# Eight column pieces for each half of the Hadamard butterflies of W2 on GpSimd

## The chip, the cores and the metric

The kernel runs on one core of a Trainium2 chip. The metric is the device time of one execution in microseconds (us), as the median of several runs. The core's engines run their own instruction streams side by side and meet only at semaphores: TensorE (PE, with its weight loads PEld), VectorE (DVE), ScalarE (ACT), GpSimd (POOL), and SyncE (SP), which issues most DMAs.

## The reference

The program is a decoder of two layers on x of shape (4, 256, 256), that is 1024 rows of 256. Each layer adds an attention, a cross attention and a feed-forward part to x, each followed by a layer norm. Only two neighbouring parts of the first layer matter here: the cross attention, and the feed-forward part that takes W1 (1024x256), W2 (256x1024) and W3 (1024x256).

```python
x = _layernorm(x + _L0_xattn_ref(x, ctx_2048, ctx_2048), axis=-1)
x = _layernorm(x + _L0_ffn_ref(x, L0_ffn_W1, L0_ffn_W2, L0_ffn_W3), axis=-1)
```

The feed-forward part is a gated layer, silu(W1 x) times (W3 x), then a fast Walsh-Hadamard transform of length 1024, normalised by 1/sqrt(1024), and W2. The kernel transforms W2 once instead of every hidden row, which is the same product. A transform of length 1024 is three butterfly steps over eight blocks of 128 and a 128x128 Hadamard matrix within a block.

## The kernel before

All tensors lie in one SBUF allocation named `arena`, PSUM is `psum`. The order of work on every engine is written out by hand: for each engine a function per stage, called one after the other, with semaphores between the engines.

**The cross attention of layer 0** (`cross1` on PE, ACT and DVE; about 282 to 387 us of the span). It runs over 16 units `u`, two per tile of 128 rows, and each unit has two halves, `odd`. For a unit, PE makes scores (L759), DVE takes the row maxima (L1846) and scales them (L1849), ACT takes the exponentials (L1395), DVE takes a reciprocal (L1859) and multiplies the two 128x256 probability blocks of the half by it (L1863, a pair of `tensor_scalar` for each half). PE turns them (L770), ACT copies them out (L1406), PE multiplies with the context (L782). After each second unit DVE adds the result to a tile of x (L1868), takes its mean and variance (L1665, L1667), and one unit later applies the norm (`apply_norm`, L1671). DVE runs these in program order:

```python
for u in range(2 * NT):
    if u + 1 < 2 * NT:
        bias(u + 1)
        normalise(u + 1)
    ...
    if u % 2 == 0 and u >= 2:
        add(u // 2 - 1)
    if u % 2 == 1 and u >= 3:
        apply_norm(2, u // 2 - 1)
```

**What GpSimd does beside it.** The reciprocal square root of the variance of each tile is made by `rstd_tile` on GpSimd: nine small instructions (L2268 to L2276) that begin when DVE's L1667 has signalled, and that DVE's L1671 waits for. Between them `swiglu` on GpSimd makes the butterflies of W2, for the stage that follows. There are three rounds, with blocks of 1, 2 and 4 times 256 columns, from buffer `fw2` to `fw2b` and back, and each round is one addition (L2392) and one subtraction (L2393) of 128x1024. The rounds stand between `rstd_tile(2, 2)`, `(2, 3)`, `(2, 4)` and `(2, 5)`. Each instruction adds one to the semaphore `bf_ready`; the next round waits for the count 2n. PE waits for the count 6 before the Hadamard matmuls of W2 (L812), and these wait for the end of the cross attention too.

After its butterflies and the last `rstd_tile`, GpSimd makes rotation angles for a much later stage.

Of the kernel before, what the change touches and what calls it, by code (L numbers as in the profile page):

```python
# [14 lines left out]
ALU = mybir.AluOpType  # L15
# [3 lines left out]
P = 128  # L19
B, L, D = 4, 256, 256  # L20
# [18 lines left out]
NFB = FF // P  # L39
# [155 lines left out]
def decoder(nc: bass.Bass, dram, out: bass.AP):  # L195
    with ExitStack() as ctx:
        def sem(name):
            return ctx.enter_context(nc.semaphore(name))
# [241 lines left out]
        S = {n: sem(n) for n in SEMAPHORES.split()}  # L440
# [1812 lines left out]
        def _(pool):  # L2253
# [3 lines left out]
            def step(instruction):  # L2257

                pool_steps[0] += 1
                instruction.then_inc(S["pool_step"], 1)  # L2260
                pool.wait_ge(S["pool_step"], pool_steps[0])
# [26 lines left out]
            def angles():  # L2288

                x_, k_, c_ = ANG[:, 0, :, :], ANG[:, 1, :, :], ANG[:, 2, :, :]  # L2290
                for t in range(B * KT):
                    step(pool.tensor_scalar(x_[:, t, :], attn["inv_freq"], pos_f[:, t:t + 1], None, ALU.mult))

                step(pool.tensor_scalar(k_, x_, float(1 / (2 * np.pi)), ROUND, ALU.mult, ALU.add))
                step(pool.tensor_scalar(k_, k_, ROUND, None, ALU.subtract))
                for part in (TURN_HI, TURN_LO):
                    step(pool.tensor_scalar(c_, k_, part, None, ALU.mult))
                    step(pool.tensor_tensor(x_, x_, c_, ALU.subtract))

                step(pool.tensor_scalar(c_, x_, float(np.pi / 2), None, ALU.add))  # L2300
                step(pool.tensor_scalar(k_, c_, float(np.pi), -float(2 * np.pi), ALU.is_gt, ALU.mult))
                step(pool.tensor_tensor(c_, c_, k_, ALU.add))
                pool.tensor_scalar(c_, c_, PI_MAX, -PI_MAX, ALU.min, ALU.max).then_inc(S["ang_ready"], 1)
                pool.tensor_scalar(x_, x_, PI_MAX, -PI_MAX, ALU.min, ALU.max).then_inc(S["ang_ready"], 1)

            def tables(b, part):

                def table(dst_cos, dst_sin, w, w_swap, t0, n):
                    halves = "p t (i f) -> p t i f"
                    at = KT * b + t0  # L2310
                    step(pool.tensor_tensor(dst_cos.rearrange(halves, i=2),
                                            w.rearrange("p (i f) -> p i f", i=2).unsqueeze(1).broadcast_to([P, n, 2, ROPE]),
                                            SINES[:, 2, at:at + n, :].unsqueeze(2).broadcast_to([P, n, 2, ROPE]), ALU.mult))
                    return pool.tensor_tensor(dst_sin.rearrange(halves, i=2),
                                              w_swap.rearrange("p (i f) -> p i f", i=2).unsqueeze(1).broadcast_to([P, n, 2, ROPE]),
                                              SINES[:, 0:2, at:at + n, :].rearrange("p i t f -> p t i f"), ALU.mult)

                if part == 0:
                    pool.wait_ge(S["sines_ready"], 3)
                    last = table(KCOS[:, 0:2, :], KSIN[:, 0:2, :], attn["k_w"], attn["k_w_swap"], 0, CTXT_TILES)  # L2320
                else:
                    step(table(KCOS[:, 2:, :], KSIN[:, 2:, :], attn["k_w"], attn["k_w_swap"], CTXT_TILES, KT - CTXT_TILES))
                    last = table(QCOS, QSIN, attn["q_w"], attn["q_w_swap"], CTXT_TILES, 2)
                last.then_inc(S["table_ready"], 1)

            def rstd_tile(k, i):

                pool.wait_ge(S["ln_var"], {2: 4, 5: NT + 4}[k] + i + 1)
                inverse_root(rstd[:, i:i + 1], mv[:, i, 1:2], 1.0, LN_EPS).then_inc(S["ln_rstd"], 1)
# [50 lines left out]
            def swiglu():  # L2380


                for i in range(3):
                    rstd_tile(2, i)
                pool.wait_ge(ld["ffn"], 16)
                for n, (src, dst) in enumerate(((fw2, fw2b), (fw2b, fw2), (fw2, fw2b))):
                    h = 1 << n
                    a = src.rearrange("p (g i h) d -> p g i (h d)", i=2, h=h)
                    o = dst.rearrange("p (g i h) d -> p g i (h d)", i=2, h=h)
                    if n > 0:  # L2390
                        pool.wait_ge(S["bf_ready"], 2 * n)
                    pool.tensor_tensor(o[:, :, 0, :], a[:, :, 0, :], a[:, :, 1, :], ALU.add).then_inc(S["bf_ready"], 1)  # L2392
                    pool.tensor_tensor(o[:, :, 1, :], a[:, :, 0, :], a[:, :, 1, :], ALU.subtract).then_inc(S["bf_ready"], 1)  # L2393
                    rstd_tile(2, 3 + n)
                for i in range(6, NT):
                    rstd_tile(2, i)
                pool.wait_ge(ld["pos"], 16)
                step(pool.tensor_copy(pos_f, pos_i[:, :]))
                pool.wait_ge(ld["attn"], 16)
                angles()  # L2400
                tables(0, 0)
                tables(0, 1)
# [85 lines left out]
            mamba()  # L2488
            cross1()
            swiglu()  # L2490
            ttt()
            cross2()
# [78 lines left out]
```

## Time and profile before

| what | value |
| --- | --- |
| median of 3 runs | 1164.31 us (1162.86 to 1164.93) |
| profiled execution, its time | 1170.42 us |
| its span, first to last instruction | 1168.6 us |
| mean granted TensorE clock over the span | 0.934 of full speed |
| PE, DVE, ACT, POOL busy | 87%, 64%, 54%, 45% of the span |

The profiled execution is one run with the profiler on. Its span is what the trace's times count in; its own time is 1.8 us above the span. An engine's busy share counts an instruction from its first to its last moment in the profile, also while it stands still, so a busy engine is not always a working one.

### The profile page before, as it was taken

How to read it: one execution, taken by the hardware profiler on the slowest of the kernel's cores; microseconds unless marked ns; L12 is line 12 of the kernel's file. 1: busy time of each engine (PE TensorE's matmuls, PEld its weight loads, DVE VectorE, ACT ScalarE, POOL GpSimd, SP SyncE). 2: the span in 40 equal slices, each digit the busy share in tenths (PEclk: the TensorE clock that was granted, in tenths of full speed). 3: DMA queues.
4: the chain of work that ended last, by engine and by line, in shares of the span. 5: the costliest groups of instructions: out<-in, count | busy, mean ns of one | idle time of the engine just before them, and what ended most of it. 6: DMA issues, size and time to landing. Idle time of an engine off the chain costs nothing.

```text
span 1168.6 us, 14649 instructions
## 1 busy us (share of the span) xinstructions
PE 1012.4 (87%) x4522; PEld 665.7 (57%) x4522; DVE 742.1 (64%) x1696; ACT 627.7 (54%) x1595; POOL 531.0 (45%) x749
## 2 busy tenths in 40 slices
PE   7889868797877899888899999989998999898890
PEld 2446555675543346644366666666666666664780
DVE  3689889887688222788477657765775567535334
ACT  5768878974454411234567546754665466510341
POOL 2988798864144751032424142434253423025352
PEclk9769888988998999998999999999999999998895
DMA  3132322222595000100000000000000000004983
GB/s 115 39 135 82 111 77 64 86 74 62 205 290 163 1 1 0 34 1 1 1 1 1 1 1 1 1 1 1 1 1 1 1 1 1 1 1 140 299 266 108
DMA packets 36764, 69.10 MB, mean 59 GB/s; under 512 B 3848, under 2 KB 21260, under 8 KB 35920
## 3 DMA queue, kind: packets, MB, share of 16 engines
q1 hardware_dynamic: 33856, 63.43, 17.1%
q0 software_dynamic: 2256, 4.21, 1.0%
q8 instruction: 37, 0.61, 0.2%
q10 hardware_dynamic: 576, 0.52, 0.1%
q14 instruction: 39, 0.32, 0.1%
HBM read 58.69 MB, written 17.72 MB: 65 GB/s over the span
## 4 chain that ended last, share of the span: by engine, by line
PE 39%; DVE 18%; ACT 7%; POOL 7%; issue 6%; DMA 2%; SPq 0%; ACTq 0%; POOLq 0%; DVEq 0%
PE psum L1097 6%; PE psum L1073 5%; PE psum L825 5%; PE psum L999 4%; PE psum L965 4%; PE psum L1172 2%; DVE arena L2047 2%; PE psum L1086 2%; PE psum L833 2%; ACT arena L1395 2%; DVE arena L2058 2%; DVE arena L1863 2%; POOL rows_of L2468 1%; DVE arena L2049 1%; PE psum L1180 1%
## 5 line engine op out<-in xcount | busy, mean ns | idle before, releaser
L2370 POOL TENSOR_TENSOR arena<-arena 128x1024 f32<-128x1024 f32 x64 | 155.1, 2443 | 37.8 <-PE psum L630 26.5
L2419 POOL TENSOR_TENSOR arena<-arena 128x512 f32<-128x512 f32 x48 | 53.6, 1116 | 235.6 <-DVE arena L2026 235.1
L1097 PE MATMUL psum<-arena 128*128 128x256 f32 x512 | 122.2, 380 | 5.7 <-ACT arena L1587 5.7
L1073 PE MATMUL psum<-arena 128*128 128x512 f32 x256 | 122.2, 599 | 5.2 <-ACT arena L1529 3.0
L2047 DVE TENSOR_REDUCE arena<-psum 128x1 f32<-128x512 f32 x128 | 87.8, 686 | 53.9 <-PE psum L1073 53.7
L1097 PEld LDWEIGHTS psum<-arena 128*128 128x128 f32 x512 | 96.2, 189 | 45.1 <-issue 26.9
L1587 ACT ACTIVATE arena<-psum 128x512 f32<-128x512 f32 x128 | 74.2, 598 | 65.4 <-PE psum L1086 63.8
L1818 DVE TENSOR_TENSOR_SCAN arena<-arena,psum 128x1024 f32<-128x1024 f32 x39 | 88.2, 2276 | 24.4 <-PE psum L650 20.1
L1571 ACT ACTIVATE arena<-psum,arena 128x512 f32<-128x512 f32 x128 | 98.5, 781 | 0.0
L1086 PE MATMUL psum<-arena 128*128 128x128 f32 x512 | 75.4, 278 | 12.9 <-DVE arena L2058 7.8
L2020 DVE TENSOR_TENSOR arena<-arena 128x512 f32<-128x512 f32 x48 | 33.3, 694 | 73.1 <-issue 28.7
L1086 PEld LDWEIGHTS psum<-arena 128*128 128x128 f32 x512 | 58.1, 141 | 36.6 <-DVE arena L2058 19.7
L965 PE MATMUL psum<-arena 128*128 128x512 f32 x168 | 78.8, 592 | 0.0
L630 PE MATMUL psum<-arena 128*128 128x128 f32 x512 | 74.8, 300 | 4.4 <-POOL arena L2370 4.3
L630 PEld LDWEIGHTS psum<-arena 128*128 128x128 f32 x512 | 66.6, 157 | 18.6 <-issue 11.2
L1333 ACT ACTIVATE arena<-arena 128x256 f32<-128x256 f32 x156 | 66.1, 495 | 4.8 <-PE psum L650 4.8
L2058 DVE TENSOR_SCALAR arena<-arena 128x512 f32<-128x512 f32 x128 | 65.6, 513 | 4.5
L1494 ACT ACTIVATE arena<-psum 128x512 f32<-128x512 f32 x42 | 25.1, 598 | 79.5 <-PE psum L965 73.8
L1073 PEld LDWEIGHTS psum<-arena 128*128 128x128 f32 x256 | 43.9, 192 | 39.5 <-issue 35.7
L1818 DVE TENSOR_TENSOR_SCAN arena<-psum,arena 128x1024 f32<-128x1024 f32 x25 | 57.2, 2290 | 5.6 <-POOL arena L2370 2.1
L999 PE MATMUL psum<-arena 128*128 128x256 f32 x256 | 59.6, 387 | 0.5 <-ACT arena L1220 0.5
L1513 ACT ACTIVATE arena<-arena 128x128 f32<-128x128 f32 x192 | 57.0, 309 | 0.7
(297 smaller groups left out, 2156.5 us busy)
## 6 DMA issues: line engine op xcount, KB each, us to landing
arena<-bc_rows SPq DMA_DIRECT2D x64, 256.0 KB, 3.2
arena<-experts_of SPq DMA_DIRECT2D x31, 384.0 KB, 4.1
experts_of<-in_moe SPq DMA_DIRECT2D x3, 2048.0 KB, 23.2
arena<-in_attn SPq DMA_DIRECT2D x1, 5408.0 KB, 23.9
rows_of<-arena SPq DMA_DIRECT2D x1, 3983.5 KB, 41.5
arena<-in_ffn SPq DMA_DIRECT2D x1, 3136.0 KB, 10.6
arena<-in_in SPq DMA_DIRECT2D x4, 512.0 KB, 5.4
arena<-in_ctx SPq DMA_DIRECT2D x1, 2048.0 KB, 9.6
```

What stands on the lines that cost most here:

```text
L630: mm = pe.matmul(y_at(j, t), HC[:, it % 3, j * HALF + t * P:j * HALF + (t + 1) * P], ident, start=False, stop=(st == NS - 1), is_transpose ...
L965: mm = pe.matmul(bank(7 if n >= EARLY else 6 + (n + (b > 0)) % 2), src[:, k, i * P:(i + 1) * P], w[:, k, lo:lo + 512], start=(k == 0), sto ...
L999: mm = pe.matmul(psum[:, m + 2 * (b == B), 0:D], AT[:, h, m * P:(m + 1) * P], woT[:, h, :], start=(h == 0), stop=(h == QH - 1))
L1073: mm = pe.matmul(bank(2 * (h % 2) + m), QTR[:, h, m * P:(m + 1) * P], KTR[:, h // 4, :], start=True, stop=True)
L1086: mm = pe.transpose(psum[:, 4 + m, kt * P:(kt + 1) * P], PR5[:, h % 2, m, kt * P:(kt + 1) * P], ident)
L1097: mm = pe.matmul(psum[:, 6, 0:L], v[:, (h // 4) * HD:(h // 4 + 1) * HD], PT5[:, kt, :], start=(kt == 0), stop=(kt == KT - 1))
L1571: act.activation(PR5[:, h % 2, m, :], bank(2 * (h % 2) + m), ACT.Exp, scale=q_rs[:, c:c + 1], bias=nbias[:, g % 4:g % 4 + 1], accum_out=ps ...
L1587: act.activation(PT5[:, :, m * P:(m + 1) * P], bank(4 + m).rearrange("p (k n) -> p k n", k=KT), ACT.Copy).then_inc(S["pt5_copied"], 1)
L1818: dve.tensor_tensor_scan(H[:, it % 3, :], decay, term, 0.0, ALU.mult, ALU.add).then_inc(S["h_ready"], 1)
L2047: step(dve.tensor_reduce(nmax[:, g % 4:g % 4 + 1], bank(2 * (h % 2) + m), AX.X, ALU.max, negate=True))
L2058: dve.tensor_scalar(PR5[:, h % 2, m, :], PR5[:, h % 2, m, :], rinv[:, g % 4:g % 4 + 1], None, ALU.mult)\
L2370: pool.tensor_tensor(HC[:, it % 3, :].rearrange("p (m t) -> p m t", m=2), H[:, it % 3, :].rearrange("p (m t) -> p m t", m=2), CB[:, it % 4 ...
```

## The change

Each addition and each subtraction of 128x1024 is written as eight instructions of 128x128 over the same operands. Nothing else is touched: the arithmetic, the order, the buffers and the counts of `bf_ready` stay, and only the last piece of eight carries the semaphore update. Six instructions become 48.

```diff
-                    pool.tensor_tensor(o[:, :, 0, :], a[:, :, 0, :], a[:, :, 1, :], ALU.add).then_inc(S["bf_ready"], 1)
-                    pool.tensor_tensor(o[:, :, 1, :], a[:, :, 0, :], a[:, :, 1, :], ALU.subtract).then_inc(S["bf_ready"], 1)
+                    for i, op in ((0, ALU.add), (1, ALU.subtract)):
+                        for g in range(NFB // (2 * h)):
+                            for c in range(0, h * D, P):
+                                piece = pool.tensor_tensor(o[:, g, i, c:c + P], a[:, g, 0, c:c + P], a[:, g, 1, c:c + P], op)
+                        piece.then_inc(S["bf_ready"], 1)
```

## Rows read from the trace of the kernel before

**Rows 1.** The page's head.
```profile
span 1168.6 us, 14649 instructions
```

**Rows 2.** Busy time by stretch: one with a butterfly round, one without.
```profile
core 0: us, PE busy (x) PEld busy (x) DVE busy (x) ACT busy (x) POOL busy (x), PEclk, DMA share, GB/s
332.70:346.40 13.70, 9.05 (x48) 4.59 (x46) 11.65 (x26) 5.82 (x20) 7.15 (x11) 0.88 1.10 233
...
373.60:383.10 9.50, 7.88 (x45) 4.14 (x44) 7.43 (x25) 5.82 (x20) 2.49 (x9) 1.00 0.00 0
```

**Rows 3.** The chain that ended last: start, us, what.
```profile
336.24 4.70 DVE arena L1863 x2
```

**Rows 4.** Timeline of the first round, GpSimd and VectorE instruction by instruction.
```profile
336.09 2.35 POOL L2392 TENSOR_TENSOR arena<-arena 128x1024 f32<-128x1024 f32 x1
336.24 2.35 DVE L1863 TENSOR_SCALAR arena<-arena 128x256 f32<-128x256 f32 x1
338.40 2.39 POOL L2393 TENSOR_TENSOR arena<-arena 128x1024 f32<-128x1024 f32 x1
338.51 2.43 DVE L1863 TENSOR_SCALAR arena<-arena 128x256 f32<-128x256 f32 x1
340.86 0.40 DVE L1671 TENSOR_SCALAR arena<-arena 128x256 f32<-128x256 f32 x1
```

**Rows 5.** GpSimd's timeline: first and last instructions of `rstd_tile`, and the last butterfly.
```profile
346.47 0.19 POOL L2268 TENSOR_SCALAR arena<-arena 128x1 f32<-128x1 f32 x1 [5.69 <-DVE arena L1667]
...
349.48 0.27 POOL L2276 TENSOR_SCALAR arena<-arena 128x1 f32<-128x1 f32 x1
...
360.08 0.19 POOL L2268 TENSOR_SCALAR arena<-arena 128x1 f32<-128x1 f32 x1 [5.68 <-DVE arena L1667]
...
365.62 2.40 POOL L2393 TENSOR_TENSOR arena<-arena 128x1024 f32<-128x1024 f32 x1
373.70 0.19 POOL L2268 TENSOR_SCALAR arena<-arena 128x1 f32<-128x1 f32 x1 [5.68 <-DVE arena L1667]
...
376.70 0.27 POOL L2276 TENSOR_SCALAR arena<-arena 128x1 f32<-128x1 f32 x1
383.22 0.19 POOL L2268 TENSOR_SCALAR arena<-arena 128x1 f32<-128x1 f32 x1 [6.25 <-DVE arena L1667]
```

**Rows 6.** VectorE's timeline of a tile, from the last round's end.
```profile
368.09 0.40 DVE L1671 TENSOR_SCALAR arena<-arena 128x256 f32<-128x256 f32 x1
...
370.58 0.62 DVE L1863 TENSOR_SCALAR arena<-arena 128x256 f32<-128x256 f32 x2
...
373.42 0.18 DVE L1667 BATCH_NORM_AGGREGATE arena<-arena 128x2 f32<-128x6 f32 x1
...
377.60 0.41 DVE L1671 TENSOR_SCALAR arena<-arena 128x256 f32<-128x256 f32 x1
```

**Rows 7.** GpSimd's timeline of two-input instructions of 128x256.
```profile
452.85 0.73 POOL L2311 TENSOR_TENSOR arena<-arena 128x256 f32<-128x256 f32 x1 [26.98 <-ACT arena L1419]
453.65 0.73 POOL L2314 TENSOR_TENSOR arena<-arena 128x256 f32<-128x256 f32 x1
454.34 0.73 POOL L2311 TENSOR_TENSOR arena<-arena 128x256 f32<-128x256 f32 x1
```

**Rows 8.** Timeline of the first stage, GpSimd and VectorE.
```profile
38.80 1.26 POOL L2339 TENSOR_TENSOR arena<-arena 128x512 f32<-128x512 f32 x1
38.95 2.20 DVE L1767 TENSOR_TENSOR arena<-arena 128x1024 f32<-128x1024 f32 x1
40.04 2.54 POOL L2338 TENSOR_SCALAR arena<-arena 128x512 f32<-128x512 f32 x1
```

**Rows 9.** Timeline late in the span, sixteen short copies on GpSimd.
```profile
1041.62 5.62 POOL L2462 COPY arena<-arena 128x256 f32<-128x256 f32 x16
...
1043.95 0.62 DVE L1671 TENSOR_SCALAR arena<-arena 128x256 f32<-128x256 f32 x1
```

**Rows 10.** Single lines: durations in ns (min/median/max), first and last start.
```profile
L1671 DVE TENSOR_SCALAR arena<-arena x44: 402/407/624, 282.4 to 1163.6; 128x256 f32<-128x256 f32 x44
...
L2338 POOL TENSOR_SCALAR arena<-arena x12: 1564/1568/2537, 20.6 to 56.0; 128x512 f32<-128x512 f32 x12
```

**Rows 11.** PE's timeline, the Hadamard matmuls.
```profile
387.26 3.71 PE L812 MATMUL psum<-arena 128*128 128x512 f32 x8 [1.58 <-DVE arena L1868]
```

## The prediction and its working

> **What bounds the kernel now.** The page gives a span of 1168.6 us [rows 1]. I read the page first, then the chain that ended last around the butterflies, then the timelines of GpSimd and VectorE there, and last the places elsewhere in the trace where short GpSimd instructions meet VectorE.
>
> In the chain the cross attention of layer 0 runs through VectorE and ScalarE, and one piece stands out: a pair of L1863 that takes 4.70 us [rows 3], where the same pair takes 0.62 us in a stretch without butterflies [rows 6]. There are three such pairs in the chain, alike, one for each round. Instruction by instruction the reason is plain [rows 4]: the addition on GpSimd runs from 336.09 to 338.44, and the first L1863, begun at 336.24, ends at 338.59. The subtraction runs from 338.40 to 340.79, and the second L1863, begun at 338.51, ends at 340.94. Each ends 0.15 us after a GpSimd instruction. So VectorE stands still while a butterfly holds what both need, gets one instruction in at the boundary between the two, and stands still again.
>
> The whole stall is on the path. `rstd_tile` begins once per tile, and its beginnings are 13.61 us apart with a round between them (346.47 to 360.08) and 9.52 us without (373.70 to 383.22) [rows 5]. The difference, 4.09 us, is the pair's 4.70 less 0.62, that is 4.08. Three rounds cost 12.3 us, and that is all that can be won. PE's granted clock is 0.88 in a stretch with a round and 1.00 in one without [rows 2]; PE has nothing to do while VectorE waits. As the difference of the periods is the stall alone, that lower clock costs the path nothing, and I count nothing for its return.
>
> **The change part by part.** The six large instructions go, 48 small ones come. No wait and no semaphore count changes.
>
> *What the pieces cost GpSimd.* Pitch, from one start to the next without a wait between, is 0.69 us for 256 columns (453.65 to 454.34) [rows 7] and 2.31 us for 1024 (336.09 to 338.40) [rows 4]. The slope is (2.31 - 0.69) / 768 = 2.11 ns a column, so 128 columns take 0.69 - 0.27 = 0.42 us, and a round of sixteen 6.7 us instead of 4.7. Lower bound: no cost per instruction, 2.31 / 8 = 0.29 us, a round of 4.6. Upper bound: the pitch with a wait between, 0.80 us for 256 columns (452.85 to 453.65) [rows 7], less 0.27, is 0.53 us, a round of 8.5. I take 0.42, since the pieces wait for nothing in between, as the pair with 0.69 does not.
>
> The spans would give another price: 0.73 us at 256 columns [rows 7] and 2.35 at 1024 [rows 4] make 0.46 for 128, a round of 7.4. The Trainium skill, "Perfetto Trace Analysis", section on the per-instruction lifecycle, says that a GpSimd span in a profile is unreliable and that start-to-start spacing is the measure; by the spans GpSimd's cycle, below, would be 11.0 us and the forecast 1 us longer. Here the starts overlap the ends by 0.04 us [rows 4], which agrees with the rule.
>
> *GpSimd's cycle for a tile.* `rstd_tile` takes 3.28 us (346.47 to 349.75) [rows 5], a round 6.7, and each VectorE instruction that slips in delays the next piece by some 0.05 us, estimated from the subtraction's 2.39 against the addition's 2.35 [rows 4]. With seven of these that is 3.28 + 6.72 + 0.35 = 10.35 us.
>
> *What the pieces cost VectorE.* A stalled instruction now waits for the rest of one piece, not of 1024 columns. Between a round's start and the next L1667 there are three pairs of L1863 and one L1671, seven instructions that might wait: the stalled pair, then L1671 at 368.09, then two pairs, the first at 370.58, before L1667 at 373.42 [rows 6]. Before, the later two pairs fell behind the round's end; now they fall into it. The nearest row for one of them is an L1671 beside sixteen copies of 128x256 on GpSimd, which follow each other every 5.62 / 16 = 0.35 us [rows 9]: it took 0.62 us where the median is 0.41 [rows 10], so it waited 0.21. I take 0.20 for the first of a pair. The second finds the next piece in hand, and comes a pitch and 0.05 us after the first, 0.47 instead of 0.31 (half of the pair's 0.62): 0.16 more. L1671 behind a pair takes 0.47 instead of 0.41: 0.06 more. Sum: 3 x 0.36 + 0.06 = 1.14 us a round. Bounds: nothing, where all fall into gaps, and 7 x 0.47 = 3.3 us, where each waits a full pitch. The other VectorE instructions there read PSUM or a few columns; I count them at nothing.
>
> *The sum.* VectorE's tile becomes 9.52 + 1.14 = 10.66 us, just longer than GpSimd's 10.35, so GpSimd stays hidden. Also, `rstd_tile` may be late by 0.6 us at no cost, since it ends at 376.97 [rows 5] and L1671 comes at 377.60 [rows 6]. Against 13.61 this wins 2.95 us a round, 8.8 us in three. Nothing behind takes it back: PE's Hadamard matmuls of W2 begin at 387.26, released by VectorE's L1868, not by the butterflies [rows 11], which end at 368.02 [rows 5], 19 us before; the longer rounds use 6 us of that cover at most. If it were gone, each later microsecond would count in full.
>
> The profiled execution's span of 1168.6 would become 1159.8. The profiled run is 6.1 us above the median of the plain runs, and the gain is a difference within one stage, so I take it from the median: 1164.3 - 8.8 = 1155.5 us.
>
> **The rivals.**
>
> *VectorE gets no turn between pieces (slower).* In the old code every GpSimd instruction updates a semaphore; in the new, seven of eight do not, and no row shows such a train. If GpSimd's pieces ran into each other so that VectorE found no gap before the end of a group of eight, each pair would take 16 x 0.42 = 6.7 us instead of 4.7: 2.0 us more, three times, 1170.3 us. It decides if the pair takes more than 4.7 us. The Trainium skill, "GPSIMD Engine Reference", section on instruction dispatch, says that a GpSimd core starts the next instruction when its own share is done, with no barrier between the cores; by that rule, if some core always holds what VectorE needs, the time is the 1170.3 just given. Against it: the subtraction starts 0.04 us before the addition ends and VectorE still gets in [rows 4]; an L1671 among sixteen copies waited 0.21 us and not the 3.3 that were left of them [rows 9, 10]; and L1767 of VectorE, begun behind L2339 at 38.95, ran at its end of 40.06 and finished at 41.15, while GpSimd's next, issued at 40.04, took 2.54 us [rows 8] against a median of 1.57 [rows 10]: at a boundary VectorE has the first turn.
>
> *GpSimd becomes the bound.* At 0.53 us a piece its cycle is 3.28 + 8.5 + 0.35 = 12.1 us, L1671 waits for a late `rstd_tile`, and the gain is 1.5 us a round: 1159.8 us. For it: GpSimd's margin above is only 0.3 us beside the 0.6 that `rstd_tile` may be late. Against: the pitch without a wait.
>
> *No gain.* At 0.62 us a piece (3.28 + 16 x 0.62 + 0.35 = 13.6) or with full waits on VectorE beside a late `rstd_tile`, the time stays at 1164. The nearest rows are all below that price.
>
> **How the numbers follow.** Chances: the forecast 0.70, GpSimd as the bound 0.12, no gain 0.08, no turn for VectorE 0.10. If VectorE waited for nothing and pieces cost in proportion, 12.3 us would be won: 1152.0, the low end. Full waits of VectorE alone give 3 x (4.09 - 3.3) = 2.4 us: 1161.9, the high end, which takes in the second rival. That leaves no gain and the slower rival out, 0.18. A change of 0.2%, 2.3 us, is about what a measurement can tell from none. The forecast, the second rival and their bounds are faster by more: 0.82. Within it: 0.08. Slower: 0.10.
>
> **What would show it.** In the trace after: 48 pieces with starts 0.42 us apart; the three pairs of L1863 at about 1 us instead of 4.70, with the later pairs in a round also near 1 us; beginnings of `rstd_tile` about 10.7 us apart in the three rounds, and the wait of its L2268 for L1667 shrunk from 5.7 us to under 1; PE's clock in the stage nearer to 1.00. The prediction is wrong if a pair lasts until a group of eight has ended, if the starts are more than 0.46 us apart so that L1671 waits for GpSimd, or if the stage is shorter and a later one longer by as much.

## The result, and the profile after

The changed kernel takes 1153.2 us (median of 6 runs, 1150.48 to 1156.46) against 1164.86 for the kernel before beside it. The ratio is 0.9888 with a 95% interval of 0.9863 to 0.9913, that is 13.0 us less (10.1 to 16.0). Forecast were 8.8 us less.

The page's head of the changed kernel, to be held against [rows 1]: 42 more instructions, and 14.0 us less in this one execution.

```profile
span 1154.6 us, 14691 instructions
```

VectorE's timeline in the second round of the changed kernel, beside [rows 4, 6] (start, duration in us; in brackets the idle time ahead and what ended it):

```profile
341.56 0.62 DVE L1863 TENSOR_SCALAR arena<-arena 128x256 f32<-128x256 f32 x2
342.76 0.17 DVE L1859 RECIPROCAL arena<-arena 128x2 f32<-128x2 f32 x1 [0.58 <-ACT arena L1395]
342.96 1.10 DVE L1863 TENSOR_SCALAR arena<-arena 128x256 f32<-128x256 f32 x2
343.98 0.54 DVE L1671 TENSOR_SCALAR arena<-arena 128x256 f32<-128x256 f32 x1
...
346.61 0.91 DVE L1863 TENSOR_SCALAR arena<-arena 128x256 f32<-128x256 f32 x2
347.81 0.17 DVE L1859 RECIPROCAL arena<-arena 128x2 f32<-128x2 f32 x1 [0.28 <-ACT arena L1395]
348.01 0.86 DVE L1863 TENSOR_SCALAR arena<-arena 128x256 f32<-128x256 f32 x2
...
349.23 0.43 DVE L1665 BATCH_NORM_STATS2 arena<-arena 128x6 f32<-128x256 f32 x1
```

The stalled pair takes 1.10 us (0.92 in the first round) where it took 4.70; L1671 and the two later pairs now meet pieces too. The reader should compare the two L1859 lines. Each stands behind a first pair of its unit. Behind an undisturbed pair (0.62) VectorE waits 0.58 us for ScalarE; behind a pair that took 0.91, it waits 0.28 us. The 0.29 us that the pair lost are taken out of a wait that was there anyway.

GpSimd's timeline in the changed kernel, beside [rows 5] (first instruction of `rstd_tile`, and the trains of pieces):

```profile
332.61 7.03 POOL L2395 TENSOR_TENSOR arena<-arena 128x128 f32<-128x128 f32 x16
339.73 0.19 POOL L2268 TENSOR_SCALAR arena<-arena 128x1 f32<-128x1 f32 x1
...
342.99 7.02 POOL L2395 TENSOR_TENSOR arena<-arena 128x128 f32<-128x128 f32 x16
350.10 0.19 POOL L2268 TENSOR_SCALAR arena<-arena 128x1 f32<-128x1 f32 x1
...
353.37 7.04 POOL L2395 TENSOR_TENSOR arena<-arena 128x128 f32<-128x128 f32 x16
360.49 0.19 POOL L2268 TENSOR_SCALAR arena<-arena 128x1 f32<-128x1 f32 x1
```

A train of sixteen takes 7.03 us, 0.44 us a piece. The beginnings of `rstd_tile` are 10.37 us apart instead of 13.61, and L2268 no longer waits for L1667. In that stretch PE's granted clock is 1.00 of full speed (2.4 GHz) where it was 0.88 [rows 2]:

```profile
core 0: us, PE busy (x) PEld busy (x) DVE busy (x) ACT busy (x) POOL busy (x), PEclk, DMA share, GB/s
339.73:350.10 10.37, 8.38 (x50) 4.51 (x49) 8.58 (x25) 5.81 (x20) 9.50 (x25) 1.00 1.09 300
```

**A measure that repeats.** Nine times in the stage GpSimd begins `rstd_tile` or its four-column form. From the second beginning to the ninth is 387.97 - 312.53 = 75.44 us in the kernel before and 374.60 - 309.06 = 65.54 in the changed one: 9.9 us less. "Stage" below is this time. It repeats within 0.04 us between executions of one kernel, while the timed medians move by some us. The two profiled executions above, 14.0 us apart in their spans, differ by 3.5 us ahead of the second beginning, in code that the change does not touch, by 9.9 in the stage and by 0.6 behind it. The table has all kernels; "gain" is against the kernel before, the timed one from the ratio and its interval.

| kernel | stage, us | gain in the stage, us | gain by the timed ratio, us |
| --- | --- | --- | --- |
| before; once more (e1) | 75.44; 75.40 | 0 | -1.0 (-4.2 to 2.2) |
| changed | 65.54 | 9.9 | 13.0 (10.1 to 16.0) |
| changed, once more (e2) | 65.55 | 9.9 | 11.9 (7.8 to 16.0) |
| changed, third time (e11) | 65.57 | 9.9 | 9.9 (6.8 to 13.1) |
| update on each piece (e3) | 65.55 | 9.9 | 11.8 (6.8 to 16.7) |
| no butterflies (e4) | 63.12 | 12.3 | 14.3 (10.1 to 18.5) |
| pieces of 512 columns (e5) | 72.86 | 2.6 | 0.2 (-2.8 to 3.3) |
| pieces of 256 columns (e6) | 68.43 | 7.0 | 9.0 (6.0 to 11.9) |
| pieces of 64 columns (e7) | 72.73 | 2.7 | -2.9 (-5.8 to 0.0) |
| wait after each piece (e8) | 69.85 | 5.6 | 4.8 (2.3 to 7.2) |
| 128 columns, spread (e9) | 64.39 | 11.0 | 11.2 (7.8 to 14.6) |
| 64 columns, spread (e10) | 63.72 | 11.7 | 8.6 (5.4 to 12.0) |

### The profile page after: what moved, and what is told of

It is laid out like the page before. It is cut to its first block, busy times and chain, and to the rows that moved or that the text cites. A ratio compares the mean times of both kernels' runs of the same rounds, so it can differ in the third digit from the quotient of the medians.

```text
span 1154.6 us, 14691 instructions
## 1 busy us (share of the span) xinstructions
PE 1003.1 (87%) x4522; PEld 660.7 (57%) x4522; DVE 732.8 (63%) x1696; ACT 627.0 (54%) x1595; POOL 537.4 (47%) x791
## 4 chain that ended last, share of the span: by engine, by line
PE 42%; DVE 17%; ACT 10%; issue 7%; POOL 7%; DMA 4%; SPq 0%; POOLq 0%; ACTq 0%; DVEq 0%
PE psum L1097 6%; PE psum L1073 5%; PE psum L999 5%; PE psum L825 5%; PE psum L965 5%; DMA rows_to<-arena 3%; DVE arena L2047 2%; PE psum L1086 2%; PE psum L833 2%; DVE arena L2058 2%; PE psum L630 2%; ACT arena L1395 2%; ACT arena L1333 2%; PE psum L650 1%; POOL rows_of L2471 1%
## 5 line engine op out<-in xcount | busy, mean ns | idle before, releaser
L1587 ACT ACTIVATE arena<-psum 128x512 f32<-128x512 f32 x128 | 74.1, 598 | 65.5 <-PE psum L1086 63.8
L2020 DVE TENSOR_TENSOR arena<-arena 128x512 f32<-128x512 f32 x48 | 33.2, 693 | 73.9 <-issue 28.7
L630 PEld LDWEIGHTS psum<-arena 128*128 128x128 f32 x512 | 67.2, 158 | 19.2 <-POOL arena L2370 10.1
```

The source lines that it names most:

```text
L630: mm = pe.matmul(y_at(j, t), HC[:, it % 3, j * HALF + t * P:j * HALF + (t + 1) * P], ident, start=False, stop=(st == NS - 1), is_transpose ...
```

## The experiments

**The kernel before, once more (e1).** No edit.

> The kernel before, unchanged, run once more beside itself. If the measured 13 us are all the change's, both sets agree within 1 us, and the profile has its first rstd_tile of the three rounds (the third L2268 of single columns in the stage) at 332.9 us as before, not 3.5 us earlier as in the changed kernel. If part of the 13 us is drift between executions ahead of the stage, that start moves by some us between two executions of this one kernel, and so does the time.

Measured: 1165.65 us, ratio 1.0009 (0.9981 to 1.0036), and the third single-column `rstd_tile` of the stage at 328.24 us, where the first execution had 332.86. So two executions of one kernel reach the first round 4.6 us apart, in code that the change does not touch. Over the eleven profiles whose code ahead of the first round is the same it lies between 324.5 and 333.2 us. Of the 4.6 us, 1.6 arise in a stretch that the last section shows; the other 3.0 lie ahead of that stretch, and their cause is not shown. The timed ratio of a kernel therefore holds several us that are not the change's.

**The changed kernel, twice more (e2, e11).** No edit.

> The changed kernel once more. If the gain is what the three tiles lost, 3 x (13.61 - 10.37) = 9.7 us and nothing else, the ratio comes out near 0.9915 (1154.5 us). If something beyond the stage gains too, it stays at 0.989 (1151.5 us).

> The changed kernel a third time, beside the two above. If the gain is that of the stage, 9.9 us, the ratio is near 0.9915; if the 2 us that the first two comparisons showed beyond it belong to the change, it is near 0.9895 again, and the first rstd_tile of the rounds starts below 330 us again.

Measured: 1153.4 us, ratio 0.9898 (0.9863 to 0.9933), and 1156.1 us, ratio 0.9915 (0.9888 to 0.9942). The stage is 65.55 and 65.57 us. The third comparison gives what the stage gives, 9.9 us; the first two give 2 to 3 us more, and the second's interval still holds 9.9. What comes after the stage (from the ninth beginning to the end) is 780.6 and 779.6 us in the two profiles of the kernel before and 780.0, 779.0 and 781.8 in the three of the changed one: a scatter of 2.8 us, and no gain or loss to be seen in it.

**An update on every piece (e3).**

```diff
-                                piece = pool.tensor_tensor(...)
-                        piece.then_inc(S["bf_ready"], 1)
+                                pool.tensor_tensor(...).then_inc(S["bf_ready"], 1)
```

with 16n and 48 as the counts waited for.

> Every one of the 48 pieces updates the semaphore, as every GpSimd instruction of the old code does. If a boundary between instructions lets VectorE in whether or not it carries an update, the tile period stays 10.4 us and the time equals that of the changed kernel within 1 us. If the trains without updates were handed over less often or more cheaply, the period moves by more than 0.3 us a round, 1 us in three.

Measured: 1154.71 us, ratio 0.9899 (0.9857 to 0.9942); the stage is 65.55 us and the tile period 10.35 to 10.39, as in the changed kernel. The time is 1.3 us above that of the changed kernel beside it, inside the scatter. Whether a piece updates a semaphore makes no difference to VectorE's turn. The rival in which VectorE finds no gap in a train without updates had fallen with the changed kernel's own trace, where a pair takes 1.10 us and not 6.7.

**No butterflies (e4).** The three rounds and PE's wait for them are taken out, and the matmuls of L812 read W2 as loaded.

> The three rounds are left out; PE transforms W2 within its blocks of 128 only, so the output lacks the butterflies. This is the ceiling. If the stage alone counts, the tile period is 9.5 us in every tile and the time is 12.3 us below the kernel before, about 2.6 us below the changed kernel. If the stalls cost something beyond their tiles, it is more than 14 us below.

Measured: 1151.66 us, ratio 0.9877 (0.9841 to 0.9913); tile periods of 9.43 to 9.59 us, stage 63.12. The ceiling in the stage is 12.3 us as worked out, and the changed kernel reaches 9.9 of it. By time the gain is 14.3 us (10.1 to 18.5), which does not decide whether the stalls cost something beyond their tiles; the tiles behind the rounds are no shorter than before.

**Wider pieces (e5, e6).** Pieces of 512 and of 256 columns, the width `w` in place of `P` (two rows of 256 where a piece is wider than a block).

> Two pieces of 512 columns for each half. If VectorE gets one instruction in at each boundary and loses the rest of the piece in hand (pitch 0.15 + 512 x 2.11 ns = 1.23 us), the stalled pair takes about 2.5 us, the L1671 behind it about 1.3, the round ends before the next pair, and the tile period is 12.4 us: 3.6 us below the kernel before. If GpSimd's own cycle set the period of the changed kernel, this one with a shorter cycle (3.3 + 4.9 us) would have a shorter period than 10.4 us.

> Four pieces of 256 columns for each half, pitch 0.69 us, a round 5.5 us. By VectorE's waits: first pair 1.5 us, L1671 0.75, the second pair somewhat later, part of it taken up where VectorE waits for ScalarE anyway, the third pair free; period 10.9 us, 8 us below the kernel before and 1.5 to 2 above the changed one. If GpSimd's cycle set the period, it would fall to 9.5 to 9.6 us and the time below the changed kernel's.

Measured: 1167.25 us, ratio 0.9998 (0.9972 to 1.0024), stage 72.86; and 1158.11 us, ratio 0.9923 (0.9898 to 0.9949), stage 68.43. The periods are 12.75 us (12.4 expected) and 11.28 (10.9 expected). VectorE's timeline in the first round of the kernel with 512 columns:

```profile
336.60 2.54 DVE L1863 TENSOR_SCALAR arena<-arena 128x256 f32<-128x256 f32 x2
339.06 1.36 DVE L1671 TENSOR_SCALAR arena<-arena 128x256 f32<-128x256 f32 x1
340.34 0.68 DVE L1846 TENSOR_REDUCE arena<-psum 128x2 f32<-128x512 f32 x1
341.05 0.52 DVE L1849 TENSOR_SCALAR arena<-arena 128x2 f32<-128x2 f32 x1
```

and in the second round of the kernel with 256:

```profile
343.57 1.46 DVE L1863 TENSOR_SCALAR arena<-arena 128x256 f32<-128x256 f32 x2
344.95 0.82 DVE L1671 TENSOR_SCALAR arena<-arena 128x256 f32<-128x256 f32 x1
345.69 0.68 DVE L1846 TENSOR_REDUCE arena<-psum 128x2 f32<-128x512 f32 x1
346.40 0.66 DVE L1849 TENSOR_SCALAR arena<-arena 128x2 f32<-128x2 f32 x1
346.98 0.68 DVE L1846 TENSOR_REDUCE arena<-psum 128x2 f32<-128x512 f32 x1
347.69 0.74 DVE L1849 TENSOR_SCALAR arena<-arena 128x2 f32<-128x2 f32 x1
```

The pair and L1671 take what the rest of a piece in hand costs at each width: three instructions of VectorE use up three boundaries. L1846, which reads PSUM, is at 0.66 to 0.69 us in all kernels. L1849 is what the expectation missed: it works on two columns, 0.17 us alone, and stands still for a piece like the others. With that the two periods are explained. The shorter GpSimd cycle of both kernels did not shorten the period. That alone says only that VectorE's waits set it here; for the changed kernel the row that decides is L1671, which waits for GpSimd's L2276 in none of the three rounds.

**Narrower pieces (e7).** Pieces of 64 columns.

> Sixteen pieces of 64 columns for each half, pitch 0.15 + 64 x 2.11 ns = 0.285 us, a round 9.1 us. VectorE's waits are smaller still, but GpSimd's cycle is 3.3 + 9.1 + 0.4 = 12.8 us and becomes the bound: L1671 waits for rstd_tile, the period is 12.5 to 12.8 us, the gain 2.5 to 3.5 us. If small pieces cost nothing beyond their columns, the round stays at 6.7 us and the period at 10.2.

Measured: 1169.12 us, ratio 1.0025 (1.0000 to 1.0050), stage 72.73, periods 12.65 to 12.85 us. Line L1671 of this kernel (durations in ns, and what its engine waited for ahead of it: us, times):

```profile
L1671 DVE TENSOR_SCALAR arena<-arena x44: 401/407/608, 278.2 to 1157.5; 128x256 f32<-128x256 f32 x44
its engine sat idle before it (us, times) until:
  POOL arena L2276: 18.1, 7
```

and its GpSimd in the second round:

```profile
340.77 9.42 POOL L2397 TENSOR_TENSOR arena<-arena 128x64 f32<-128x64 f32 x32
```

In the changed kernel L1671 waits for L2276 10.0 us in 4 times, before its rounds or behind them; here it is 18.1 us in 7, three more, one for each round. A piece of 64 costs 9.42 / 32 = 0.29 us, so the fixed part of a piece is paid twice as often and GpSimd is the bound. In time this kernel lost 5.6 us more than its stage shows, and why is not shown; the last section looks at its one profile.

**A wait after each piece (e8).**

```diff
-                                piece = pool.tensor_tensor(...)
+                                step(pool.tensor_tensor(...))
```

The last piece of eight keeps its update of `bf_ready` and has no wait.

> The pieces of 128 columns, but GpSimd waits for each to end before the next. Pitch 0.42 + 0.11 = 0.53 us, a round 8.5, GpSimd's cycle 12.1 us: GpSimd is the bound, L1671 waits for a late rstd_tile, the gain falls to about 4.5 to 5 us. VectorE's pairs are no longer than in the changed kernel (0.85 to 1.1 us). If VectorE's waits and not GpSimd's cycle set the period here too, it stays near 10.4 us.

Measured: 1161.53 us, ratio 0.9959 (0.9938 to 0.9980), stage 69.85, periods 11.73 to 11.88. A train takes 8.4 us, 0.53 a piece, and L1671 waits for GpSimd in the rounds:

```profile
351.59 0.53 DVE L1671 TENSOR_SCALAR arena<-arena 128x256 f32<-128x256 f32 x1 [1.25 <-POOL arena L2276]
```

This is the rival in which GpSimd becomes the bound, at the price it named (0.53 us a piece) and with about its gain (4.5 us forecast for it; 5.6 in the stage, 4.8 by time).

**The pieces spread over six tiles (e9 with 128 columns, e10 with 64).** Half a round per tile, begun when L1671 of that tile is done. Shown is a part of the edit.

```diff
+                        pool.wait_ge(S["x_ready"], NT + 2 * n + i + 1)
                         for g in range(NFB // (2 * h)):
...
                         piece.then_inc(S["bf_ready"], 1)
-                    rstd_tile(2, 3 + n)
+                        rstd_tile(2, 2 * n + i + 1)
```

> The same 48 pieces of 128 columns, but one half of a round per tile: GpSimd starts the eight pieces of a half when VectorE's L1671 of a tile is done, in the six tiles 0 to 5. If a piece costs only where it meets an instruction of VectorE that is on the path, the pair and the L1671 at a round's start (0.62 us a round) cost nothing more, the tile period falls from 10.4 to 9.6 to 9.8 us, and the stage from the third rstd_tile to the last is 43.5 to 44 us against 45.2 in the changed kernel: 1.2 to 1.7 us below it. If the cost goes by the number of pieces wherever they stand, it stays at 45.2 us in all tiles together.

> As before with pieces of 64 columns: a half takes 4.7 us instead of 3.5, which a tile now has room for (3.3 + 1 + 4.7 us under 9.5). If each meeting costs the rest of a piece, meetings cost 0.29 us at most and the stage is 43 to 43.5 us. If more and shorter pieces only meet VectorE more often, it is no better than with 128.

Measured: 1154.74 us, ratio 0.9904 (0.9875 to 0.9933), stage 64.39; and 1158.27 us, ratio 0.9926 (0.9897 to 0.9954), stage 63.72. From the third single-column `rstd_tile` on they take 43.64 and 43.25 us against 45.2, as expected (the whole stage wins less, as the first halves now lie in tiles ahead of that). VectorE in a tile of the kernel with 128 columns:

```profile
342.99 0.62 DVE L1863 TENSOR_SCALAR arena<-arena 128x256 f32<-128x256 f32 x2
343.52 0.41 DVE L1671 TENSOR_SCALAR arena<-arena 128x256 f32<-128x256 f32 x1
343.84 0.68 DVE L1846 TENSOR_REDUCE arena<-psum 128x2 f32<-128x512 f32 x1
344.56 0.35 DVE L1849 TENSOR_SCALAR arena<-arena 128x2 f32<-128x2 f32 x1
...
346.20 0.96 DVE L1863 TENSOR_SCALAR arena<-arena 128x256 f32<-128x256 f32 x2
```

The first pair and L1671 are at their undisturbed lengths; what remains is an L1849 and a pair whose loss ScalarE's wait takes up. The place of a piece counts, not only its width. In the stage both beat the changed kernel, by 1.15 and 1.8 us. By time they can't be told from it: 1154.74 and 1158.27 us beside 1156.1 in the same comparison.

## Why the prediction was right or wrong

**What bounds the stage: right.** VectorE stood still for a whole 1024 columns, twice a round, and 12.3 us were to be won. The kernel without butterflies shows 12.3 in the stage.

**The pitch of a piece: right.** 0.42 us was forecast; 0.44 was measured in trains in which VectorE takes its turns, 3.46 / 8 = 0.43 in the spread kernel. Piece by piece the starts are 0.41 to 0.42 us apart where no VectorE instruction slips in and 0.46 to 0.47 where one does, so the 0.05 us that was priced for each of these holds too. The price by the spans, a round of 7.4 us, is out, and so is the lower bound, no cost per instruction: rounds take 4.7, 5.1, 5.7, 7.0 and 9.4 us with pieces of 1024, 512, 256, 128 and 64 columns.

**GpSimd's cycle: right, and hidden.** 10.35 us forecast, 10.37 the period, in which GpSimd waits for no other engine. It looks like the bound and is not: L1671 does not wait for L2276 in the rounds, and shorter cycles at 512 and 256 columns make the period longer.

**VectorE's waits: wrong, the term of the stage's sum that failed.** The sum "3 x 0.36 + 0.06 = 1.14 us a round" is to be held against VectorE's own tile, from one L1667 to the next:

```profile
329.12 0.18 DVE L1667 BATCH_NORM_AGGREGATE arena<-arena 128x2 f32<-128x6 f32 x1
...
339.31 0.18 DVE L1667 BATCH_NORM_AGGREGATE arena<-arena 128x2 f32<-128x6 f32 x1
...
349.69 0.18 DVE L1667 BATCH_NORM_AGGREGATE arena<-arena 128x2 f32<-128x6 f32 x1
...
360.07 0.18 DVE L1667 BATCH_NORM_AGGREGATE arena<-arena 128x2 f32<-128x6 f32 x1
...
369.59 0.18 DVE L1667 BATCH_NORM_AGGREGATE arena<-arena 128x2 f32<-128x6 f32 x1
```

The three rounds take 10.19, 10.38 and 10.38 us and the tile behind them 9.52, so a round costs 0.67, 0.86 and 0.86. The first pair costs 0.48 (1.10 for 0.62; in the first round 0.30), L1671 behind it 0.14 more than in its place alone (0.46 us of the chain for 0.32), the last pair 0.23 (0.86 less its 0.62). The middle pair loses 0.29 us, nearly as priced, and costs nothing, because VectorE has to wait for ScalarE behind it. A pair's length was priced where its loss on the path was wanted, and the row with the wait behind it was not looked at. Its 3 x 0.36 = 1.1 us make up the 1.0 us by which the three rounds cost less than forecast (2.4 for 3.4); the errors of the other three prices nearly cancel, which is luck.

**What was counted at nothing: right by luck.** L1849 was put aside for its two columns. It keeps its 0.17 to 0.19 us in the changed kernel, since it falls between pieces, but took 0.52 and 0.74 with wider ones, and 0.35 and 0.41 in the spread kernel at the same 128 columns. L1665 reads 256 columns from memory and so fits neither of the two reasons given; it keeps its 0.43 us.

**From the stage to the time: wrong, the step that put the result outside the range.** The prediction took the gain as "a difference within one stage" and counted everything outside that stage at nothing. Its low end, 1152.0, was the median of three runs less all that the stage can give, 12.3 us; less the measured 13.0 that median would be 1151.3. The stage gave 9.9 us and lies within the range; the other 3.1 us of the first comparison are not the stage's. So of the 4.2 us between the forecast and the measured gain, 1.1 are the term above and 3.1 are what was counted at nothing. The medians of the kernel before were 1164.9, 1165.6, 1166.8 and 1166.1 us in its four sets, the last two on other chips, and its profiles alone reach the first round 4.6 us apart, a scatter that the range should have held. Of the 3 us beyond the stage, none is left in the third comparison. Whether a part of them is the change's stays open; no part of the traces outside the stage shows it.

**The rivals.** No turn for VectorE: fallen (1.10 us a pair in the changed kernel; e3). The Trainium skill, "GPSIMD Engine Reference", section on instruction dispatch, has the cores go on to the next instruction without a barrier; no run here shows that this kept VectorE out, as trains without updates gave the same 65.5 us. GpSimd as the bound: real, at 0.53 us a piece (e8) and with 64 columns (e7). No gain: so it came out by time with 512 and 64 columns, though not at the price of a piece that it named.

**The clock: right for the stage.** It went to 1.00 and nothing was counted for it; the stage's gain is made up by VectorE's times alone.

## What to carry to other kernels

Where a long GpSimd instruction meets a VectorE instruction that waits for it, the length of the GpSimd instruction is the price of each meeting. Look up in the trace which VectorE instructions those are (here the `tensor_scalar` lines). Cut the GpSimd instruction until the pieces' fixed part (here 0.15 us of 0.42) makes GpSimd itself late, and then move the pieces to where VectorE runs other instructions or waits anyway. Price a stall by the wait that stands behind it, and hold a gain of 1% against a stage's own time when the runs of one kernel scatter by as much.

## What the runs showed of the hardware

**Turns.** In every kernel here a VectorE instruction that waited got in at a boundary between two GpSimd instructions, whatever their width, with or without semaphore updates. So these two engines meet not only at semaphores.

**Which instructions wait.** In this stage they are the three `tensor_scalar` lines, L1863, L1671 and L1849, and one of 128x2 waits as one of 128x256 does. VectorE's other instructions do not wait, and it is not reading PSUM that spares them: the reciprocal L1859 and the batch-norm line L1665 work from `arena` to `arena` as the three do, run while a piece of 128 or 64 columns is under way, and keep 0.17 and 0.43 us in every one of these kernels, as L1846 and L1868, which read PSUM, keep 0.66 to 0.69 and 0.41 to 0.42. Working in memory is not enough to wait, then; what sets the `tensor_scalar` apart, no run here was made to find. The two-input L1767 of the first stage, read as the prediction reads it [rows 8], waits too.

**PE's clock ahead of the stage.** GpSimd's last product of the first layer's attention and its first `rstd_tile` are apart by 28.5 to 28.7, 30.9 to 31.0 or 32.4 to 32.6 us, in three groups over the thirteen profiles, in the same code. The stretch in the kernel before, run once more (30.92 us):

```profile
core 0: us, PE busy (x) PEld busy (x) DVE busy (x) ACT busy (x) POOL busy (x), PEclk, DMA share, GB/s
271.90:302.82 30.92, 23.84 (x130) 17.39 (x131) 18.28 (x65) 10.04 (x32) 2.32 (x2) 0.83 0.00 1
```

and in the changed kernel, run once more (28.65 us):

```profile
272.50:301.15 28.65, 21.55 (x130) 15.82 (x131) 18.24 (x65) 10.02 (x32) 2.36 (x2) 0.94 0.00 1
```

The same 130 matmuls are busy for 23.84 us at a granted clock of 0.83 and for 21.55 at 0.94. In the first profile of the kernel before it was 0.79 and 32.54 us. That is up to 4 us between executions, decided before the change begins. The stretch itself begins between 270.5 and 275.3 us, a further scatter whose cause is not shown.

**A clock that fell behind the stage.** With pieces of 64 columns L1671 of the last round comes late, PE idles 3.92 us for what follows from it, and its next matmuls run at the lower level, 1.2 GHz. Then the clock is back at 2.4 GHz, and falls a second time under the sixteen matmuls of L825, which took 7.13 us in the changed kernel. PE's timeline in that kernel, and its windows (columns as above):

```profile
368.98 3.31 PE L782 MATMUL psum<-arena 128*32 128x256 f32 x8 [3.92 <-ACT arena L1406]
...
376.44 3.71 PE L812 MATMUL psum<-arena 128*128 128x512 f32 x8 [0.51 <-DVE arena L1868]
...
384.04 8.83 PE L825 MATMUL psum<-arena 128*128 128x512 f32 x16 [0.47 <-ACT arena L1220]
```

```profile
370.00:374.00 4.00, 4.00 (x15) 2.12 (x13) 1.59 (x6) 0.92 (x2) 1.64 (x7) 0.50 0.00 0
374.40:384.20 9.80, 7.62 (x31) 3.65 (x30) 1.86 (x5) 5.27 (x13) 6.07 (x19) 1.00 0.01 2
384.40:387.80 3.40, 3.40 (x5) 1.35 (x4) 0.00 (x0) 1.16 (x2) 2.77 (x7) 0.50 0.00 0
```

The second fall costs 1.7 us in this profile. It needs neither narrow pieces nor a late L1671: the same sixteen matmuls take 8.74 us with a wait after each piece and 8.68 without any butterflies, where no L1671 is late (L824 there):

```profile
375.45 8.68 PE L824 MATMUL psum<-arena 128*128 128x512 f32 x16 [0.47 <-ACT arena L1219]
```

In the other ten profiles they take 7.13 us, with the same short waits of PE ahead of them. Why the clock falls there in three executions stays open, and so does why the kernel with 64 columns lost 5.6 us beyond its stage by time. Before the change the clock fell in the rounds too, and was back at 1.00 behind them [rows 2].
